# Linear attention with the eight features innermost and the nine values outside them

## The diff under test

In three places the order of the two innermost axes is exchanged, from feature and value (`f v`) to value and feature (`v f`): in the key-value products, in the running sums and query products, and in the view that the reduction takes of the products. The reduction's result keeps its layout.

```diff
@@ multiply_features
-                cum = kv_cum[:, i % 2, g * HD * V1:(g + 1) * HD * V1].rearrange("p (f v) -> p f v", f=HD)
+                cum = kv_cum[:, i % 2, g * HD * V1:(g + 1) * HD * V1].rearrange("p (v f) -> p v f", f=HD)
                 dst = prod[:, i % 2, g * R * HD * V1:(g + 1) * R * HD * V1]
-                last = eng.tensor_tensor(dst.rearrange("p (r f v) -> p r f v", r=R, f=HD),
-                                         broadcast_free(qf, 3, V1), broadcast_free(cum, 1, R), ALU.mult)
+                last = eng.tensor_tensor(dst.rearrange("p (r v f) -> p r v f", r=R, f=HD),
+                                         broadcast_free(qf, 2, V1), broadcast_free(cum, 1, R), ALU.mult)
@@ att_kv
-                pool.tensor_tensor(kv[:, i, :].rearrange("p (g f v) -> p g f v", g=G, f=HD),
-                                   broadcast_free(key, 3, V1), broadcast_free(v_ones[:, i], 2, HD), ALU.mult
+                pool.tensor_tensor(kv[:, i, :].rearrange("p (g v f) -> p g v f", g=G, f=HD),
+                                   broadcast_free(key, 2, V1), broadcast_free(v_ones[:, i], 3, HD), ALU.mult
@@ att_red
-                dve.tensor_reduce(num_den[:, i], prod[:, i % 2, :].rearrange("p (h f v) -> p h v f", h=H, f=HD),
+                dve.tensor_reduce(num_den[:, i], prod[:, i % 2, :].rearrange("p (h v f) -> p h v f", h=H, f=HD),
```

## What the kernel has to compute

```python
x = x + 0.5 * ffn(layernorm(x))      # 8 experts, top 2, and one shared
x = x + attention(layernorm(x))
x = x + 0.5 * ffn(layernorm(x))
```

```python
qf = elu(q) + 1; kf = elu(k) + 1
kv = einsum('bhsf,bhsd->bhsfd', kf, v)
kv_cum = cumsum(kv, axis=2)                      # over the tokens
num = einsum('bhsf,bhsfd->bhsd', qf, kv_cum)
den = einsum('bhsf,bhsf->bhs', qf, cumsum(kf, axis=2))[..., None] + EPS
o = num / den
```

## The kernel as it stood

| | |
|---|---|
| median of 3 runs | 584.54 us (575.5 to 589.08) |
| profiled execution | 577.92 us, span 576.2 us |
| TensorE busy | 476.4 us (83%) |
| VectorE busy | 383.2 us (67%) |
| GpSimd busy | 231.0 us (40%) |
| ScalarE busy | 197.7 us (34%) |
| mean granted clock of TensorE | 0.887 |
| reductions over the features, VectorE | 32, 72.2 us in all, 2255 ns each |
| query products, GpSimd | 104, 69.0 us in all, 700 ns each |
| query products, VectorE | 24, 13.0 us in all, 599 ns each |
| key-value products, GpSimd | 32, 22.4 us in all, 722 ns each |

### Profiler output for the unedited kernel

How to read it: one execution, slowest core, us unless ns; L and a number is a source line. 1 busy time by engine, 2 the same in 40 slices (tenths; PEclk the granted TensorE clock), 3 DMA queues, 4 the chain that set the end, 5 groups by cost and what they waited for, 6 DMA issues and landing times. The chain is left out here.

```text
span 576.2 us, 6724 instructions
## 1 busy us (share of the span) xinstructions
PE 476.4 (83%) x1805; PEld 300.9 (52%) x1805; DVE 383.2 (67%) x1060; ACT 197.7 (34%) x364; POOL 231.0 (40%) x396
## 2 busy tenths in 40 slices
PE   2798997665399988998999899998899789866297
PEld 2465654434165645665666556665566455524253
DVE  2665449644965896679757975797678775694253
ACT  2343532132125432453245423551355226210131
POOL 4202432077062835374336724581549046130300
PEclk9999769765698998999799999998999979886589
DMA  5000000000000000000000000000000000000000
GB/s 151 1 1 18 1 2 0 18 1 0 1 18 1 19 2 19 2 18 0 17 1 10 8 0 18 0 18 0 0 0 18 2 1 1 15 4 0 2 18 18
DMA packets 13118, 6.10 MB, mean 11 GB/s; under 512 B 3524, under 2 KB 13096, under 8 KB 13096
## 3 DMA queue, kind: packets, MB, share of 16 engines
q10 hardware_dynamic: 6736, 2.99, 1.8%
q1 hardware_dynamic: 6360, 2.86, 1.8%
HBM read 3.75 MB, written 2.10 MB: 10 GB/s over the span
## 5 line engine op out<-in xcount | busy, mean ns | idle before, releaser
L931 PE MATMUL ps_down<-hidden,wd 128*128 128x512 f32 (+1 forms) x224 | 124.9, 657 | 1.9 <-DVE hidden L769 1.9
L583 ACT ACTIVATE silu_g<-ps_gate 128x512 f32<-128x512 f32 (+1 forms) x112 | 66.8, 596 | 158.1 <-PE ps_gate L939 157.1
L759 DVE TENSOR_TENSOR gated<-silu_g,ps_up 128x512 f32<-128x512 f32 x96 | 65.5, 683 | 61.8 <-PE ps_up L939 46.7
L344 POOL TENSOR_TENSOR prod<-qk_feat,kv_cum 128x288 f32<-128x288 f32 x104 | 69.0, 700 | 32.0 <-DVE num_den L810 19.3
L810 DVE TENSOR_REDUCE num_den<-prod 128x144 f32<-128x1152 f32 x32 | 72.2, 2255 | 6.1 <-POOL prod L344 5.8
L967 PE MATMUL ps_w<-wT,spread 16*128 16x512 f32 x96 | 49.5, 516 | 26.8 <-DVE hidden L769 25.7
L769 DVE TENSOR_TENSOR hidden<-gated,ps_w 128x512 f32<-128x512 f32 x96 | 65.2, 679 | 9.4 <-PE ps_w L967 8.0
L937 PE MATMUL ps_gate<-fyT_hi,wg_hi 128*128 128x512 f32 (+1 forms) x112 | 67.0, 598 | 0.0
L931 PEld LDWEIGHTS ps_down<-hidden,wd 128*128 128x128 f32 (+1 forms) x224 | 42.3, 208 | 27.2 <-issue 16.5
L967 PEld LDWEIGHTS ps_w<-wT,spread 16*128 16x128 f32 x96 | 18.1, 189 | 72.9 <-DVE hidden L769 36.8
L938 PE MATMUL ps_gate<-fyT_lo,wg_hi 128*128 128x512 f32 (+1 forms) x112 | 48.7, 435 | 0.0
(11 more groups left out here) (165 smaller groups left out, 894.6 us busy)
## 6 DMA issues: line engine op xcount, KB each, us to landing
x_next<-in_L_attn_x SPq DMA_DIRECT2D x8, 256.0 KB, 2.7
out<-y_out ACTq DMA_DIRECT2D x8, 256.0 KB, 2.2
wg_raw<-in_L_ffn_Wg ACTq DMA_DIRECT2D x1, 384.0 KB, 4.5
wu_raw<-in_L_ffn_Wu ACTq DMA_DIRECT2D x1, 384.0 KB, 5.9
wd<-in_L_ffn_Wd SPq DMA_DIRECT2D x1, 384.0 KB, 4.4
wqkv_raw<-in_L_attn_Wq SPq DMA_DIRECT2D x1, 64.0 KB
wo_raw<-in_L_attn_Wo SPq DMA_DIRECT2D x1, 64.0 KB
gamma_b<-in_L_attn_gamma SPq DMA_DIRECT2D x1, 64.0 KB
```

The costliest lines, as they stand in the source:

```text
L344: last = eng.tensor_tensor(dst.rearrange("p (r f v) -> p r f v", r=R, f=HD), broadcast_free(qf, 3, V1), broadcast_free(cum, 1, R), ALU.mult)
L583: act.activation(silu_g[b][0:rows, :], ps_gate[b][0:rows, :], ACT.Silu).then_inc(silu_made, 1)
L759: dve.tensor_tensor(gated[b][:], silu_g[b][:], ps_up[b][:], ALU.mult).then_inc(gated_made, 2 if m == 1 else 1)
L931: last = pe.matmul(ps_down[:], wd[0:rows, m, :], hidden[0:rows, m, :], start=(m == 0), stop=(m == STEPS - 1))
```

## Expected

TensorE was taken to bound the steady part, only nearly, and the attention chain the ramp; 8 us from twelve reductions plus 8.5 us from twenty made about 16.5 us off 584.5, so 568 us, range 555 to 582.

## On the chip

Run time went up by 3.3%.

The change made the kernel slower. The changed kernel took 611.0 us in the median of ten runs (594.25 to 615.99), the kernel before 581.71 us (573.49 to 589.08) beside it. The ratio is 1.033, 95% interval 1.023 to 1.043.

What follows compares the result with a forecast made beforehand.

Steps and rivals of the forecast that it cites:

- The reduction falls to 1.35 us because it reads adjacent elements: VectorE's reduction: reading 1152 elements one after another instead of stepping over nine takes about 1.35 us, down from 2255 ns.
- The rival, a fixed price for each of the 144 results: VectorE's reduction pays per result, not for its stride; time stays at 584 us; the outcome within 2% was given 0.36.
- The products cost nothing more: The products keep their counts and number of elements, so they were charged nothing.
- About 16.5 of the 29 us lie on the path: Of 29 us of VectorE saved over 32 reductions, only about 16.5 us shorten the kernel's 584.5 us.
- 8 us were put down to the ramp and the end: Twelve reductions of the first two chunks and the last sit in the attention chain: 0.7 us each, 8 us.
- 8.5 us to the five steady chunks: The other twenty reductions, four to a stretch, can get back at most 11 us in all; 8.5 us taken.
- The steady chunks can only give time back, from nothing to 2.2 us a stretch: Each steady stretch regains at most the 2.2 us by which TensorE is idler in it than in its neighbour.
- The 19.3 us of waits: GpSimd's products wait 19.3 us in all for reductions to free their buffer, told of the ramp's attention chain.

## Looking back

### Why the prediction was wrong

The prediction was 568 us, 16.5 us faster; the changed kernel is 3.3% slower.

The main cause is a collision between VectorE and GpSimd that the faster reduction set off and GpSimd's slower products made longer. In the five steady chunks the slow reduction used to stop GpSimd's query products for 0.84 to 0.88 us, and a small addition of the routing on VectorE ran in that pause in 0.18 us. With the fast reduction GpSimd works through without a pause, and the addition, though it needs 0.18 us, is held until GpSimd's last instruction, 5.26 us, with everything that TensorE waits for behind it. Making GpSimd wait for that addition, and nothing else, brought the changed kernel from 1.033 to 0.978 of the kernel before (567.9 us against 581.8). The collision alone doesn't give the sign, though: with the fast reduction and the old products the addition was held too, for 4.2 to 4.4 us, and the kernel stayed where it was (0.998, interval 0.993 to 1.002).

The Trainium skill bears on this ("SBUF — State Buffer", sections "SBUF: two separate sides" and "Who interferes with whom"): VectorE and GpSimd share a pair of SBUF ports under an exclusive lock. An addition of a constant from SBUF to SBUF can take it, an instruction with two SBUF inputs needs it against a GpSimd instruction that reads SBUF, and a reduction never does. The trace agrees on who is held: the addition with a constant (5.26 us) and, when a tile of ones took the constant's place, the one with two SBUF inputs (5.28 us), and not the reductions (1.35 us). On the length of the hold trace and page differ, and the trace decides: by the page the loser waits for the one instruction that has the ports, but here five more products (the first at 333.88) and an addition of GpSimd started after VectorE's addition, at 333.68, and it came behind them all.

Step by step:

- **The reduction falls to 1.35 us because it reads adjacent elements.** Right: 1350 ns. The Trainium skill ("Vector Engine (DVE) Microarchitecture Reference", section "Measured stream behaviour on trn2") says that a stream keeps its full rate only in runs of two or more adjacent 4-byte words that start on an 8-byte boundary; the runs agree, since changing only the order in which the reduction reads brought it from 2255 to 1348 ns. The rival, a fixed price for each of the 144 results, fell with it.
- **The products cost nothing more.** Wrong: on GpSimd they went from 700 to 812 ns, 11.6 us in all; put in alone, with the slow reductions kept, they made the kernel 1.3% slower (interval 0.1 to 2.6%). Beside the fast reduction and the hold they weigh more: they are what lies between 0.998 and 1.033. That nothing was charged for them had no reason but their equal number.
- **About 16.5 of the 29 us lie on the path.** Near, once the hold is gone: 2.2% faster (12.6 us of 581.8) with the slower products and 2.7% (15.6 us of 579.3) with the old ones, each with an interval of over a percent to either side. The split was less near: 8 us were put down to the ramp and the end and 8.5 us to the five steady chunks, and the profiled executions show 5.5 us outside and 4.3 us in four steady periods for the changed kernel with the added wait. The stretch from 320 to 350 us holds three whole reductions, not four as was read.
- **The steady chunks can only give time back, from nothing to 2.2 us a stretch, and GpSimd's waits for the reductions belong to the ramp of the first chunks.** This step failed. The steady chunks were to give 8.5 us; four of their periods took 21.9 us more instead. The 19.3 us of waits were read as one sum. Five of the seven, 0.84 to 0.88 us each and 4.3 us together, lay in the steady chunks, and those were of use: they let VectorE's addition through. No term stood in the sum for what would run in GpSimd's waits once they were gone.

How a hold of five times 5.1 us grows: the changed kernel has a span of 600.9 us and the same kernel with the added wait 566.4, 34.5 us apart. Of these, 4.4 us lie ahead of the first steady chunk, where the two kernels do the same, and aren't the hold's. The added length of the five additions is 5 x (5.26 - 1.04) = 21 us. TensorE is busy for 503.5 us with the hold and 475.7 without, for the same 1805 matmuls, above all because after each of the five stalls it works on for 6.8 to 10.2 us with half the clock (0.88 granted over the stretch of the five steady chunks, against 0.97 without the hold). So part of the price is paid in clock and not in idle time: TensorE's idle time is 97.4 us against 90.7.

### What to carry to other kernels

A wait that goes away frees two engines to run together: before shortening an instruction that another engine waits for, read what runs in that wait, and which of the instructions near it can't run beside the freed engine. When a faster instruction leaves its engine's busy time unchanged, look for the instruction whose maximum has left its median (here 182 and 5282 ns); it names the collision, and one wait in the right place may be the whole repair.

### What the runs showed of the hardware

- A VectorE addition of 32 elements a partition, 0.18 us long by itself, was held for up to 5.28 us, over the starts of six more GpSimd instructions, when GpSimd's multiplies and additions on SBUF followed each other without a pause. VectorE had been idle for 0.64 us before it. In the kernel with the slow reductions and the slower products it followed a reduction directly, and got in at GpSimd's next boundary without a visible pause (0.31 us). In all seven traces the twenty instructions held past GpSimd's next boundary had 0.63 to 0.88 us of idle time of VectorE before them, and those directly behind another VectorE instruction never were (one got in between two products of one tile, 0.39 us long). No run changed this alone, so the reason is open.
- TensorE stalls of 3.10 to 3.22 us in the changed kernel were each followed by 6.8 to 10.2 us at 0.50 of the clock (1.2 GHz), five times out of five. Behind the stalls of 1.89 to 1.98 us in the same place of the kernel before there were none of these in three chunks and 3.4 us in the other two.
- GpSimd's product of 288 elements took 812 ns instead of 700 when the repeated axis of its first input moved from the innermost place to the one outside the eight features. The key-value product, in which the same was done to the key and the opposite to the values, stayed at 711 to 722 ns. No run tells why.
- A reduction of 1152 numbers took 2255 ns with the summed elements nine apart and 1350 ns with them adjacent, though an addition that reads 64 elements nine apart took 210 ns in both kernels.
